# Attention on one Trainium2 core: the next four heads' score products are issued ahead of the transposes of the third head's P

**Trace summary.** The page is one execution under the profiler, slowest core; times in us unless marked ns, Lnnn a source line. Parts: engine busy times, 40 slices in busy tenths (PEclk is TensorE's granted clock), DMA queues, the critical chain, the costliest instruction groups (busy, mean ns, idle before and its releaser), DMA issues. The chain is left out here.

```text
span 3082.6 us, 42614 instructions
## 1 busy us (share of the span) xinstructions
PE 2828.9 (92%) x15456; PEld 2176.4 (71%) x15456; DVE 1590.5 (52%) x2633; ACT 1013.0 (33%) x2345; POOL 567.5 (18%) x532
## 2 busy tenths in 40 slices
PE   7999999999997999999999588988898886999998
PEld 5777777777765777877787466666666655777765
DVE  6787687787674222222221476766776672221122
ACT  6244334333314222212221354444444433222221
POOL 0542453353250100000000011111111110000000
PEclk9999999999998999999999799998999898999999
DMA  3101101101005100111101310111011005112111
GB/s 122 47 10 41 41 0 41 41 0 41 28 7 173 55 29 26 54 54 54 54 0 41 127 42 17 45 48 54 20 41 48 34 28 165 45 41 82 41 41 41
DMA packets 85274, 148.02 MB, mean 48 GB/s; under 512 B 3824, under 2 KB 17776, under 8 KB 85200
## 3 DMA queue, kind: packets, MB, share of 16 engines
q1 hardware_dynamic: 85200, 147.03, 13.7%
HBM read 113.46 MB, written 33.55 MB: 48 GB/s over the span
## 5 line engine op out<-in xcount | busy, mean ns | idle before, releaser
L1202 ACT ACTIVATE at_pr<-at_sc,at_nm 128x256 f32<-128x256 f32 x512 | 236.1, 479 | 251.6 <-DVE at_nm L1349 233.3
L72 PE MATMUL gm_ps<-gm_u_hi,gm_gu_hi 128*128 128x512 f32 (+1 forms) x704 | 279.2, 397 | 4.2 <-DVE gm_gu_lo L157 4.2
L948 DVE TENSOR_TENSOR gm_m_lo<-gm_m,gm_m_hi 128x512 fp32r<-128x512 f32 (+1 forms) x88 | 60.9, 692 | 425.8 <-ACT gm_m_hi L875 425.8
L73 PE MATMUL gm_ps<-gm_u_lo,gm_gu_hi 128*128 128x512 f32 (+1 forms) x704 | 280.2, 398 | 0.0
L74 PE MATMUL gm_ps<-gm_u_hi,gm_gu_lo 128*128 128x512 f32 (+1 forms) x704 | 278.2, 395 | 0.0
L1515 PE MATMUL at_pt<-at_cols,at_pr 128*128 128x128 f32 x1024 | 167.0, 287 | 119.1 <-DVE at_pT L1355 114.4
L72 PE MATMUL mx_ps<-mx_u_hi,mx_win_hi 128*128 128x512 f32 x576 | 240.0, 417 | 7.1 <-DVE mx_xdt L478 6.2
L1515 PEld LDWEIGHTS at_pt<-at_cols,at_pr 128*128 128x128 f32 x1024 | 120.7, 144 | 177.7 <-DVE at_pT L1355 107.0
L73 PE MATMUL mx_ps<-mx_u_lo,mx_win_hi 128*128 128x512 f32 x576 | 235.0, 408 | 0.0
L74 PE MATMUL mx_ps<-mx_u_hi,mx_win_lo 128*128 128x512 f32 x576 | 233.5, 405 | 0.0
L1355 DVE COPY at_pT<-at_pt 128x512 f32<-128x512 f32 x256 | 175.5, 686 | 105.3 <-PE at_pt L1515 101.7
(11 more groups left out here) (264 smaller groups left out, 6262.8 us busy)
## 6 DMA issues: line engine op xcount, KB each, us to landing
mx_xf<-in_x SPq DMA_DIRECT2D x8, 1024.0 KB, 7.5
mx_xr<-in_x SPq DMA_DIRECT2D x8, 1024.0 KB, 5.9
h_scratch<-mx_xr SPq DMA_DIRECT2D x8, 1024.0 KB, 5.0
gm_hf<-h_scratch SPq DMA_DIRECT2D x8, 1024.0 KB, 8.1
gm_xr<-in_x SPq DMA_DIRECT2D x8, 1024.0 KB, 7.2
gm_r<-h_scratch SPq DMA_DIRECT2D x8, 1024.0 KB, 6.1
x_scratch<-gm_r SPq DMA_DIRECT2D x8, 1024.0 KB, 5.1
at_xf<-x_scratch SPq DMA_DIRECT2D x8, 1024.0 KB, 7.3
```

The lines of the kernel that those rows point to most:

```text
L72: nc.tensor.matmul(out, l_hi, r_hi, start=first, stop=False)
L73: nc.tensor.matmul(out, l_hi, r_lo, start=False, stop=False)
L948: V.tensor_tensor(m_lo[j % 2][0:n, :], m[j % 2][0:n, :], m_hi[j % 2][0:n, :].bitcast(F32), ALU.subtract).then_inc(s["ml"], 1)
L1202: A(pr[h][:, t, :], SC[h][:, SEQ * t:SEQ * t + SEQ], ACT.Exp, bias=nm[:, 4 * n + h, t:t + 1], accum_out=sums[:, 2 * b + t, 4 * g + h:4 * g ...
```

**Timings so far.**

| quantity | value |
|---|---|
| median of 3 runs | 3084.33 us |
| profiled execution, its own time | 3084.36 us |
| its span in the profile | 3082.6 us |
| granted TensorE clock, mean share of full speed | 0.954 |
| PE, DVE, ACT, POOL busy, whole span | 2828.9 (92%), 1590.5 (52%), 1013.0 (33%), 567.5 (18%) us |
| a middle tile of attention, 1951 to 2048 us: PE, DVE, ACT, POOL busy of 97.0 us | 81.67, 64.95, 41.03, 12.12 us |

**Task.**

```python
q = (Q @ Wq.T + bq).reshape(b, vc, h, hd)
k = (K @ Wk.T + bk).reshape(b, vc, h, hd)
v = (V @ Wv.T + bv).reshape(b, vc, h, hd)
atten = jnp.einsum('bqhd,bkhd->bhqk', q, k) / np.sqrt(hd).astype(jnp.float32)
atten = jax.nn.softmax(atten, axis=3)
out = jnp.einsum('bhqd,bdhv->bqhv', atten, v).reshape(b, vc, d_model)
return out @ Wo.T + bo
...
x = _layernorm(x + _L0_xattn_ref(x, ctx_1024, ctx_1024, ...), axis=-1)
```

**Modification.** One call of `turn_p` moves behind the score products in TensorE's order; the wait for all eight exponentials of the step now stands ahead of it too. The other engines' programs are the same.

```diff
                     if has(i, 2 * n + 1, more):
                         project(i, 2 * n + 1, 1)
-                    turn_p(i, n, 2)
                     pe.wait_ge(s["e"], 8 * QS * i + 8 * n + 8)
                     if n + 1 < QS:
                         scores(i, n + 1)
                     elif more:
                         scores(i + 1, 0)
+                    turn_p(i, n, 2)
```

**Predicted.** TensorE's own order was taken to set the pace, broken only at VectorE's third-head copy; 12 us from steps 0 and 2 over 8 tiles plus 2 us from the first and last tile gave 14 us, 3098 us, range 3090 to 3106.

**Effect.** The edit cost 0.53% of the run time.

| quantity | before | after |
|---|---|---|
| median | 3083.53 us | 3099.78 us |
| lowest to highest | 3080.57 to 3084.49 us (5 runs) | 3097.13 to 3102.13 us (5 runs) |
| ratio, 95% interval | | 1.0053 (1.0039 to 1.0068) |
| span of the profiled execution | 3082.6 us | 3097.9 us |
| PE busy, whole span | 2828.9 us | 2834.3 us |

The kernel is slower by 0.5%, and the two ranges do not meet. One execution of a kernel further down (VectorE's row maxima first) took 4765.62 us at a mean granted clock of 0.553, a slow state, and is left out there. VectorE's busy time (1592.5 us against 1590.5) is practically as before, as it should be when nothing but TensorE's order changes.

What follows compares the result with a forecast made beforehand.

Steps and rivals of the forecast that it cites:

- What bounds the kernel, and where: Where the change acts, TensorE's own order sets the pace, broken only where fourth-head transposes wait for VectorE's third-head copy.
- VectorE cannot use the earlier scores: In a step, VectorE gains nothing from scores going first, since its next row maxima stand behind the copy.
- The exposed steps: Steps 0 and 2 of a tile: third to fourth head 2.37 us instead of 1.62, TensorE losing 0.75 us each.
- Steps 1 and 3 to 7: In these steps of a tile VectorE reaches the copy late anyway, so nothing is lost; step 6 already needs 2.32 us.
- The sum: Whole kernel: 12 us from two steps in 8 tiles plus 2 us from first and last tile, 14 us.
- The edge tiles: First and last tile lack some of VectorE's work and expose about two or three steps more, 2 us.
- The strongest other way: VectorE late in steps 0 and 2 too, or later waits swallow the delay: about 3085 us; within 0.2%, chance 0.09.

**Why the prediction was right in its mechanism, and which of its terms were off.**

The attention of a tile runs in eight steps of four heads, 0 to 7. The main cause of the 0.5% is shown: moving the third head's transposes behind the scores uncovers VectorE's copy of that head. All transposes of P (the exponentials) go through one PSUM bank, so the fourth head's transposes cannot start until the third head is copied out, and the scores used to fill that time. The fourth head's transposes now start 2.35 us after the block of scores and third head's transposes begins, instead of 1.54 to 1.62 us, in the two steps of eight (0 and 2) in which VectorE had been nearly on time. That, with 0.09 us more ahead of the block, is 1.72 us for each middle tile.

**What bounds the kernel, and where.** The prediction said that TensorE's own order sets the pace and that it breaks only at the copy. It held: the summed wait of the P transposes for that copy rose from 114.4 us (55 waits) to 124.5 us (68 waits), and with the transposes moved in steps 0 and 2 only the kernel took 3094.68 us, a ratio of 1.0037 (1.0025 to 1.0049) of the full change's 1.0053 (1.0039 to 1.0068).

**VectorE cannot use the earlier scores.** The prediction said that the row maxima stand behind the copy. The trace shows VectorE idle for 0.72 us with finished scores. Letting it take two row maxima ahead of the copy did not help but took 94.1 us more (3193.88 us), for then the copy came later still. It is the copy that TensorE waits for, not the softmax: in the middle tiles TensorE shows no wait for the exponentials, before or after.

**The exposed steps.** Steps 0 and 2 were predicted to lose 0.75 us each: a block of 2.37 us (about 1.0 for the scores, 0.64 to the copy, 0.73 to the next transposes) in place of 1.62. It measured 2.35 us (0.91, 0.69 and 0.75), so three small errors cancel. The fourth head's transposes came 0.81 us later within the block in step 0 (1.54 to 2.35 us) and 0.73 us later in step 2 (1.62 to 2.35). Steps 1 and 3 to 7 were predicted to lose nothing; steps 1, 3 and 7 lost 0.01, 0.03 and 0.07 us, and steps 4 to 6 swing by up to 1.6 us either way (with the granted clock, as far as that was followed) and come out 0.1 us shorter for each middle tile. With half a projection issued between the third and the fourth head's transposes, so that the copy is covered in either order, the loss in the two steps fell from 0.90 and 0.81 us to 0.17 and 0.18, though the whole-kernel difference between changed and unchanged order then was still 8.4 us (3059.0 against 3050.56), about half of what it was, and that remainder is only partly explained.

**The term that was missed.** The sum had no price for putting the scores right behind a projection. Scores start 0.33 us after the last projection matmul (1983.62 to 1983.95), where the transposes started 0.24 us after it (1977.84 to 1978.08): 0.09 us in each step, which is why the loss of steps 0 and 2 is 0.91 and 0.81 us and not 0.81 and 0.73, and why step 7 is not quite even. Where a wait for VectorE stood already, as in steps 1 and 3, the wait takes it up. It is worth 8 x 2 x 0.09 = 1.4 us in the exposed steps. The scores use 32 rows of the array at a time, the projection 128. The Trainium skill, "TensorEngine Tiling (Array Packing)", section "Key Properties", says that changing the tiling mode drains TensorE; the 0.09 us would fit that, but no run here separates it from other causes.

**The edge tiles.** They were to add 2 us beyond the two exposed steps, by two or three more steps exposed there. In the last tile the trace shows two: steps 1 and 7 bring the fourth head 0.90 us later, as steps 0 and 2 do, and the tile is 3.9 us longer up to its last fourth head. The first tile ends 2.6 us later than before, but 1.5 us of that is a slow clock in its first step (0.51 against 0.99), and its scores had started 1.0 us earlier. So the term had its reason in the last tile; in the first it is not shown. Then luck comes in. Behind the last step, the stage's last 12 projection matmuls follow a wait of 2.78 us in both kernels. The windows view (window, length, busy time and instructions of PE, PEld, DVE, ACT and POOL, granted clock, DMA share, GB/s) shows them before:

```profile
2552.65:2558.14 5.49, 5.49 (x12) 3.79 (x12) 2.07 (x3) 0.00 (x0) 0.00 (x0) 0.50 0.00 0
```

and after:

```profile
2569.43:2572.47 3.04, 3.04 (x12) 2.18 (x12) 2.03 (x3) 0.00 (x0) 0.00 (x0) 1.00 0.00 0
```

The same work is 2.45 us shorter, at twice the granted clock. The changed kernel is 16.9 us behind at the last fourth head, 14.3 us at the end of the stage's matmuls and 15.3 us at the end of the kernel. So 14 us predicted against 16.2 us between the medians (3099.78 - 3083.53) is closer than the single terms deserve: the missed 0.09 us and this clock pull opposite ways.

**The strongest other way.** The prediction's rival was that VectorE is late in steps 0 and 2 as well, or that later waits swallow the delay. VectorE was late there, but little: its copy started 0.81 and 0.89 us after the third head's transposes, against 0.69 after the change, where it is idle until they are done. This held up the fourth head by about 0.1 us in step 2. The long wait of step 5 did not swallow the delay: it was 7.25 us before and 7.10 after, as everything in the tile, that wait included, follows TensorE's own order and simply shifts.

**What to carry to other kernels.**

Before an instruction is moved ahead of another, look at what the other one's consumer needs: a transfer through a single buffer (transpose, copy out, transpose again) wants independent work between its two uses, and work that stood there was cover, not delay. Read the loss per step as the new chain (scores, transposes, copy) against the time at which the consumer would have been late anyway; only steps without such lateness pay. An earlier result is worth nothing if the engine that takes it has an older instruction in front that depends on what was pushed back.

**What the runs showed of the hardware that was not expected.**

- A wait can cost more than its length. Where the wait at the end of step 6 grew from 0.78 to 1.86 us (with VectorE's row maxima first), the granted clock behind it was 0.51 for 3.3 us (the 1.2 GHz level; 1.00 in the window before it), and a 128x512 projection matmul took 0.63 us instead of 0.40. In all six middle tiles the clock over the 4 us behind this wait was 0.57.
- The same wait does not always cost the same. In the kernel before, the wait of 1.78 us at the end of step 4 was followed over 4 us by a clock of 0.58 to 0.60 in three middle tiles and of 1.00 in the other three; the stretch from the scores issued in step 4 to those issued in step 5, which holds that wait, took 12.94 us in the former and about 11.40 in the latter. After the change, behind a wait of 1.64 us, it was 0.57 to 0.58 in two tiles and 1.00 in four. A difference of a few us between two single traces can come from this alone. What decides it is not shown here.
